# Value products of two attention layers with high and low parts of V side by side in one weight tile, and a new order of the work around them

## The chip, the cores and the metric

One core of one Trainium2 chip runs the whole program. The metric is the device time of one execution in microseconds (us). The engines are TensorE (PE), VectorE (DVE), ScalarE (ACT), GpSimd (POOL) and SyncE (SP), which issues the transfers.

## What is computed

Two cross-attention layers, one after the other, on 8 x 1024 tokens of width 512, with 16 heads of 32 and a context of 64 rows for each of the 8 batches; all in float32.

```python
# layer 0
q, k, v = x @ Wq + bq, ctx @ Wk + bk, ctx @ Wv + bv          # split in 16 heads
out = softmax(q @ k.T / sqrt(32)) @ v                        # 64 keys
x = x + out @ Wo + bo
x = x + gelu(x @ W1 + b1) @ W2 + b2                          # 512 -> 2048 -> 512
# layer 1
Q, K, V = relu(x @ Wq.T + bq), relu(ctx @ Wk.T + bk), relu(ctx @ Wv.T + bv)
out = softmax(masked(Q @ K.T / sqrt(32)), causal) @ V        # the first 64 tokens of a batch are masked causally
x = layer_norm(out + x) * gamma + beta
```

## The kernel before

**Precision.** Each product of two float32 matrices is made of three products of `F32R` operands: a number is split into a high part (a copy rounded to F32R) and a low part (the rest), and hi x hi, hi x lo and lo x hi are summed in PSUM. Copies to the high part are ACT's; the subtractions that give the low part are DVE's, or POOL's where the source is in SBUF.

**Tiles.** The tokens are cut into 16 tiles of 512; activations lie with features on the 128 partitions, in C = 4 chunks, and tokens along the free side (N = 512). A batch has two tiles, u = 0 and u = 1. Tile numbers 0 to 15 are the first phase (layer 0 and the first half of its MLP), 16 to 31 the second (the second half of the MLP, then layer 1). x after the MLP's first half passes through DRAM between the phases.

**The order.** Each engine has its program written out by hand (`opening`, `body` through `over_periods`, `closing`), and semaphores join them. One `body(second, a, m)` runs the attention of tile a beside the MLP of tile m: 15 bodies in either phase hold both (a = 1 to 15 and 16 to 30), two more hold only an MLP, tile 0's attention is in `opening` and tile 31's in `closing`. On PE a body is eight `first` (12 matmuls each, W1), eight `then` (12 each, W2), four `queries` (12 each), four `score` (12 matmuls of 256 columns), four `turn` (8 transposes of probabilities), four `values`, and in the first phase four `project` (12 each, Wo), in the second four `turn_out` (4 transposes each). `first` and `then` write the two PSUM banks of `mlp` in turn, `queries`, `values`, `project` and `turn_out` the two banks of `acc`.

**The values.** For chunk c (four heads) the transposed probabilities `pT_hi` and `pT_lo` (L624, L942) hold two halves e, with the 64 keys of two heads each. `v_hl` holds V's high and low part as separate weight tiles, in which only the columns of the two heads of e are filled. PE's `values` (L1335) makes six matmuls a chunk, all into the bank `acc[:, c % 2]`:

```python
for e in range(2):
    for part, x in ((0, pT_hi), (0, pT_lo), (1, pT_hi)):
        mm = pe.matmul(acc[:, c % 2], v_hl[:, part, c, e], x[:, c % 2, e], ...)
```

In the first phase ACT copies the bank to `xo_hi` (L630) and DVE subtracts for `xo_lo` (L956), both needed by `project`; in the second one DVE instruction adds the bank to `x_res` (L953). Chunk c + 2 waits until chunk c is read; chunk c + 1 has a bank of its own.

**Around them.** ACT in the second half of a body: `exps(a, 3)` (L599), a table load, `gelu` 4 (L650) and its high part `g_hi` (L656), `gelu` 5, `high_probs(a, 2)`, `gelu` 6, `high_probs(a, 3)`, `gelu` 7. DVE: `shift` (L912, L914: maximum and subtraction of a score tile), `add_mlp` (L889), `invert` (L923), `low_hidden` (L875: `g_lo`), `low_probs` (L942). POOL: `normalise` (L420), `low_hidden_in` (L425), `low_x2` (L433). PE's `turn` of chunk c waits until `pT_lo` of chunk c - 1 is made, `first` 5 for `add_mlp` 3, `first` 6 for `gelu` 4, `then` 4 for `low_hidden` 7 at its tenth matmul.

**The opening** also makes K and V of both layers (`kv_group`, two banks of `mlp`), splits them (`high_kv` L769, `low_kv` L505) and stores them in DRAM (`store_kv` L267); `high_kv(g)` waits until the store of g - 2 has landed.

## Time and profile before

| | |
|---|---|
| median of 3 runs (range) | 2574.99 us (2574.05 to 2580.88) |
| the profiled execution | 2578.15 us, span 2576.3 us |
| mean granted clock of TensorE | 0.994 of full speed |
| instructions | 33924 |

The span is the time between the first and the last instruction of the profiled execution; 1.85 us of its time lie around it. A row of a timeline begins with the start and the duration of one instruction (or of several alike, with xcount), and ends, where its engine was idle before it, with that time and what ended it. Matmuls overlap: the next one starts before the one before has ended.

### The profile page before, as it was taken

How to read it: one execution, taken by the hardware profiler on the slowest of the kernel's cores; microseconds unless marked ns; L12 is line 12 of the kernel's file. 1: busy time of each engine (PE TensorE's matmuls, PEld its weight loads, DVE VectorE, ACT ScalarE, POOL GpSimd, SP SyncE). 2: the span in 40 equal slices, each digit the busy share in tenths (PEclk: the TensorE clock that was granted, in tenths of full speed). 3: DMA queues.
4: the chain of work that ended last, by engine and by line, in shares of the span. 5: the costliest groups of instructions: out<-in, count | busy, mean ns of one | idle time of the engine just before them, and what ended most of it. 6: DMA issues, size and time to landing. Idle time of an engine off the chain costs nothing.

```text
span 2576.3 us, 33924 instructions
## 1 busy us (share of the span) xinstructions
PE 2509.3 (97%) x12360; PEld 2101.5 (82%) x12360; DVE 1352.5 (52%) x1936; ACT 1135.2 (44%) x1638; POOL 869.4 (34%) x605
## 2 busy tenths in 40 slices
PE   8899999999999999999999999999999999999996
PEld 7688888888888888888888888888888888888885
DVE  6455544555445554455432555555565655556566
ACT  5434333343333433334333454555445544554554
POOL 5421222212222122221202255444444554444445
PEclk9899999999999999999999999999999999999998
DMA  6602222022220222202243112121211112121200
GB/s 221 211 24 82 86 87 82 10 82 87 86 78 14 82 87 86 69 23 82 70 136 123 33 39 69 50 74 65 74 65 55 35 56 67 65 74 65 73 18 33
DMA packets 150937, 187.84 MB, mean 73 GB/s; under 512 B 58033, under 2 KB 66481, under 8 KB 150833
## 3 DMA queue, kind: packets, MB, share of 16 engines
q1 hardware_dynamic: 150832, 186.30, 21.9%
q8 instruction: 83, 1.36, 0.2%
q14 instruction: 22, 0.17, 0.0%
HBM read 110.25 MB, written 75.76 MB: 72 GB/s over the span
## 4 chain that ended last, share of the span: by engine, by line
PE 85%; DVE 7%; ACT 3%; issue 2%; POOL 1%; SPq 1%; DMA 1%; DVEq 0%; ACTq 0%
PE mlp L1233 26%; PE mlp L1255 23%; PE acc L1282 12%; PE acc L1365 7%; PE acc L1349 6%; PE turned L1332 4%; DVE row_max L912 2%; PE scores L1314 2%; DVE probs L914 2%; PE scores L1316 2%; PE scores L1318 2%; PE acc L1378 1%; ACT g_full L650 1%; ACT g_hi L656 1%; DVE pT_lo L942 1%
## 5 line engine op out<-in xcount | busy, mean ns | idle before, releaser
L420 POOL TENSOR_TENSOR probs<-probs,row_inv 128x1024 f32<-128x1024 f32 x126 | 240.3, 1907 | 747.8 <-DVE row_inv L935 532.2
L875 DVE TENSOR_TENSOR g_lo<-g_full,g_hi 128x512 fp32r<-128x512 f32 x256 | 212.4, 830 | 520.2 <-ACT g_hi L656 520.2
L650 ACT ACTIVATE g_full<-mlp,bias 128x512 f32<-128x512 f32 x256 | 176.3, 689 | 361.1 <-PE mlp L1233 360.9
L599 ACT ACTIVATE probs<-probs 128x1024 f32<-128x1024 f32 x126 | 133.5, 1060 | 355.3 <-DVE probs L914 355.3
L889 DVE TENSOR_TENSOR x_res<-mlp,x_res 128x512 f32<-128x512 f32 x192 | 132.2, 688 | 253.4 <-PE mlp L1255 253.4
L425 POOL TENSOR_TENSOR h_lo<-x_res,h_hi 128x512 fp32r<-128x512 f32 x64 | 82.5, 1290 | 419.0 <-ACT h_hi L642 419.0
L1233 PE MATMUL mlp<-h_hi,w1b_hi 128*128 128x512 f32 x512 | 204.9, 400 | 5.5 <-DVE x_res L889 5.5
L1282 PE MATMUL acc<-xo_hi,wq_hi 128*128 128x512 f32 x512 | 202.0, 395 | 3.5 <-DVE k_lo L1079 2.4
L1255 PE MATMUL mlp<-g_hi,w2b_hi 128*128 128x512 f32 x512 | 203.9, 398 | 0.3
L1233 PE MATMUL mlp<-h_hi,w1a_hi 128*128 128x512 f32 x512 | 202.1, 395 | 0.0
L1282 PE MATMUL acc<-xo_lo,wq_hi 128*128 128x512 f32 x512 | 200.3, 391 | 0.0
L1255 PE MATMUL mlp<-g_hi,w2a_hi 128*128 128x512 f32 x512 | 199.8, 390 | 0.3
L433 POOL TENSOR_TENSOR xo_lo<-x_res,xo_hi 128x512 fp32r<-128x512 f32 x64 | 82.8, 1294 | 347.5 <-ACT xo_hi L664 347.5
L1255 PE MATMUL mlp<-g_lo,w2b_hi 128*128 128x512 f32 x512 | 200.0, 391 | 0.0
L1255 PE MATMUL mlp<-g_hi,w2b_lo 128*128 128x512 f32 x512 | 200.0, 391 | 0.0
L1233 PE MATMUL mlp<-h_hi,w1b_lo 128*128 128x512 f32 x512 | 199.9, 390 | 0.0
L1233 PE MATMUL mlp<-h_lo,w1b_hi 128*128 128x512 f32 x512 | 199.7, 390 | 0.0
L1282 PE MATMUL acc<-xo_hi,wq_lo 128*128 128x512 f32 x512 | 199.7, 390 | 0.0
L1255 PE MATMUL mlp<-g_lo,w2a_hi 128*128 128x512 f32 x512 | 199.6, 390 | 0.0
L1233 PE MATMUL mlp<-h_hi,w1a_lo 128*128 128x512 f32 x512 | 199.5, 390 | 0.0
L1255 PE MATMUL mlp<-g_hi,w2a_lo 128*128 128x512 f32 x512 | 199.5, 390 | 0.0
L1233 PE MATMUL mlp<-h_lo,w1a_hi 128*128 128x512 f32 x512 | 199.4, 389 | 0.0
(176 smaller groups left out, 5896.3 us busy)
## 6 DMA issues: line engine op xcount, KB each, us to landing
x_in<-in_xT SPq DMA_DIRECT2D x16, 1024.0 KB, 7.1
x_res<-in_xT SPq DMA_DIRECT2D x16, 1024.0 KB, 12.6
x_hi_scratch<-h_hi SPq DMA_DIRECT2D x16, 1024.0 KB, 9.9
x_lo_scratch<-h_lo SPq DMA_DIRECT2D x16, 1024.0 KB, 11.6
y_scratch<-x_res SPq DMA_DIRECT2D x16, 1024.0 KB, 4.7
h_hi<-x_hi_scratch SPq DMA_DIRECT2D x16, 1024.0 KB, 5.4
h_lo<-x_lo_scratch SPq DMA_DIRECT2D x16, 1024.0 KB, 7.7
x_res<-y_scratch SPq DMA_DIRECT2D x16, 1024.0 KB, 5.3
```

Of the source, the lines that this page charges most:

```text
L420: pool.tensor_tensor(p3, p3, row_inv[:, c % 2].unsqueeze(2).to_broadcast([P, HEADS, S]), ALU.mult).then_inc(probs_ready, 1)
L433: pool.tensor_tensor(xo_lo[:, c], x_res[:, m.u, c], xo_hi[:, c], ALU.subtract).then_inc(x2_lo_made, 1)
L599: act.activation(probs_of(a, c), probs_of(a, c), ACT.Exp, scale=SCALE).then_inc(exp_made, 1)
L650: act.activation(g_full[:, j % 2], mlp[:, j % 2], ACT.Gelu_apprx_tanh, bias=b1[:, JH * second + j:JH * second + j + 1]).then_inc(gelu_made, 1)
L875: dve.tensor_tensor(g_lo[:, j % 4], g_full[:, j % 2], g_hi[:, j % 4], ALU.subtract).then_inc(g_lo_made, 1)
L889: dve.tensor_tensor(x, mlp[:, g % 2], x, ALU.add).then_inc(y_made, 1)
L1233: mm = pe.matmul(mlp[:, j % 2], w[:, j, c], x[:, c], start=(i == 0), stop=(i == 11))
L1255: mm = pe.matmul(mlp[:, g % 2], w[:, j, c * P:(c + 1) * P], x[:, jj], start=(i == 0), stop=(i == 11))
L1282: mm = pe.matmul(acc[:, c % 2], w[:, k, c * P:(c + 1) * P], x[:, k], start=(i == 0), stop=(i == 11))
L1332: mm = pe.transpose(turned[:, e, b * P:(b + 1) * P], probs_of(a, c)[:, at_col:at_col + P], ident[:])
L1349: mm = pe.matmul(acc[:, c % 2], v_hl[:, part, c, e], x[:, c % 2, e], start=(i == 0), stop=(i == 5))
L1365: mm = pe.matmul(acc[:, c % 2], w[:, k, c * P:(c + 1) * P], x[:, k], start=(i == 0), stop=(i == 11))
```

## The change

- `v_hl` becomes `v_cols`: for each chunk and half e one weight tile of 128 columns, in which one half holds the two heads' high part and the other half their low part (for e = 0 the high part is in the first 64 columns, for e = 1 in the last 64). One matmul by `pT_hi` and one by `pT_lo` then give hi products in 64 partitions of the bank and lo products in the other 64. `values` makes four matmuls a chunk, two into either bank of `acc` (in the last tile's odd chunks, of `mlp`). Every chunk now writes both banks.
- The halves are joined outside PE. ACT's `low_parts` copies the low half of either bank to `o_part` in the partitions of its high half. In the first phase DVE's `values` adds them into `o_full`, ACT's `values` copies that to `xo_hi`, and POOL's new `low_values` subtracts for `xo_lo`. In the second DVE's `add_banks` adds the high halves to `x_res` and `add_parts` adds `o_part`.
- The orders change: in both phases chunk 1 stands behind `first` 6 (in the first phase also behind the fourth turn, in the second ahead of it); in the first phase chunk 3 stands behind `then` 4, and all projections behind `then` 5. In the second phase `add_mlp` 3 stands ahead of `shift` 3, and `low_probs` ahead of `add_parts`.
- In the opening SP stores K of g = 8 and 9 ahead of the loads of x, and ACT's order changes.

The diff, cut to its core, with less indentation:

```diff
-v_hl = at("v_hl", [P, 2, C, 2, P], F32R, base + 88 * KB)
+v_cols = at("v_cols", [P, C, 2, P], F32R, base + 88 * KB)
+o_full = at("o_full", [P, 2, N], F32, base + 92 * KB)
+o_part = at("o_part", [P, 2, N], F32, base + 52 * KB)
 g_hi = at("g_hi", [P, 4, N], F32R, base + 96 * KB)
...
+def value_bank(a, e, c):
+    return mlp[:, e] if closes(a) and c % 2 else acc[:, e]
+
+def halves(e):
+    return slice(64 * e, 64 * e + 64), slice(64 - 64 * e, 128 - 64 * e)
+
 def kv_low_done(eng, g):
...
-                sp.dma_start(v_hl[g * S:(g + 1) * S, part, :, e,
-                                  (2 * e + g) * HD:(2 * e + g + 1) * HD].bitcast(F32),
+                col = (2 * (part ^ e) + g) * HD
+                sp.dma_start(v_cols[g * S:(g + 1) * S, :, e, col:col + HD].bitcast(F32),
                              src[e, g][:, part]).then_inc(v_loaded, 16)

...
     load_w1(0)
+    for g in range(8, 10):
+        store_kv(g)
     sp.wait_ge(x_lo_made, 4)
+    sp.dma_start(x_res[:, 0], x0_dram[:, :, columns(0)]).then_inc(res_loaded[0], 16)
     sp.dma_start(x_in[:], x0_dram[:, :, columns(1)]).then_inc(x_loaded, 16)
-    sp.dma_start(x_res[:, 0], x0_dram[:, :, columns(0)]).then_inc(res_loaded[0], 16)
     sp.dma_start(tri[:], io["tri"]).then_inc(tri_loaded, 16)
     sp.wait_ge(neg_made, 1)
     sp.dma_start(scratch["neg"], neg_all[:]).then_inc(neg_stored, 16)
-    for g in range(8, 10):
-        store_kv(g)
...
+
+def low_values(a, c):
+    pool.wait_ge(o_hi_made, 4 * a.n + c + 1)
...
+def low_parts(a, c):
+    if a is None:
+        return
+    n = 4 * a.n + c
+    act.wait_ge(v_ready, n + 1)
+    wait(act, v_added, 2 * n - 2)
+    for e in range(2):
+        rows, other = halves(e)
+        act.activation(o_part[rows, c % 2], value_bank(a, e, c)[other], ACT.Copy).then_inc(o_part_made, 1)
+
 def values(a, c):
     if a is None:
         return
-    act.wait_ge(v_ready, 4 * a.n + c + 1)
-    act.activation(xo_hi[:, c], acc[:, c % 2], ACT.Copy).then_inc(o_hi_made, 1)
+    act.wait_ge(v_added, 8 * a.n + 2 * c + 2)
+    act.activation(xo_hi[:, c], o_full[:, c % 2], ACT.Copy).then_inc(o_hi_made, 1)

 def hidden_in(a, c):
...
     high_probs(a, 1)
     exps(a, 3)
     gelu(second, m, 4)
+    low_parts(a, 0)
+    gelu(second, m, 5)
+    high_probs(a, 2)
     if not second:
         values(a, 0)
-    gelu(second, m, 5)
-    if not second:
-        values(a, 1)
-    high_probs(a, 2)
     gelu(second, m, 6)
+    low_parts(a, 1)
     high_probs(a, 3)
     gelu(second, m, 7)
+    low_parts(a, 2)
     if not second:
         if a is None:
             act.wait_ge(w2_loaded, 16 * JH)
             act.wait_ge(late_loaded, 16)
             act.wait_ge(m_ready, 8 * NT)
             split_high(wq1[0], wq1_raw, 1, wq1_hi_made)
+        values(a, 1)
         values(a, 2)
+        low_parts(a, 3)
         values(a, 3)
         for c in range(C):
             hidden_in(a, c)
             split_x(a.n + 1)
         return
     x2_high(m, 0)
+    low_parts(a, 3)
     x2_high(m, 1)
     outputs(a, 0)
     outputs(a, 1)
...
     rectify(10)
+    low_parts(a, 0)
     values(a, 0)
+    rectify(11)
+    high_probs(a, 2)
     high_kv(10, kv_masked, 3)
-    rectify(11)
+    low_parts(a, 1)
+    high_kv(11, kv_masked, 4)
     values(a, 1)
-    high_probs(a, 2)
-    high_kv(11, kv_masked, 4)
+    high_kv(12, kv_masked, 5)
+    high_probs(a, 3)
+    low_parts(a, 2)
     act.wait_ge(kvw_lo_made, 7)
     act.wait_ge(w1_loaded, 16 * JH)
     high_w1(0)
-    high_kv(12, kv_masked, 5)
-    high_probs(a, 3)
+    values(a, 2)
+    high_kv(13, kv_masked, 6)
+    low_parts(a, 3)
+    values(a, 3)
     high_w1(1)
-    high_kv(13, kv_masked, 6)
-    values(a, 2)
...
     high_probs(a, 1)
+    low_parts(a, 0)
     for b in range(QB):
         standardise(a.n - 1, b)
     high_probs(a, 2)
+    low_parts(a, 1)
     high_probs(a, 3)
+    low_parts(a, 2)
+    low_parts(a, 3)
     for b in range(QB):
...
         dve.tensor_tensor(pT_lo[:, c % 2, e], turned[:, e], pT_hi[:, c % 2, e],
                           ALU.subtract).then_inc(pT_lo_made, 1)

-def values(second, a, c):
-    if a is None:
-        return
-    if second:
-        if c == 0:
-            dve.wait_ge(sum_step, 3 * (a.n - NT) + 3)
-        dve.wait_ge(v_ready, 4 * a.n + c + 1)
-        x = x_res[:, a.u, c]
-        dve.tensor_tensor(x, acc[:, c % 2], x, ALU.add).then_inc(v_done, 1)
-    else:
-        dve.wait_ge(o_hi_made, 4 * a.n + c + 1)
-        dve.tensor_tensor(xo_lo[:, c], acc[:, c % 2], xo_hi[:, c], ALU.subtract).then_inc(v_done, 1)
+def values(a, c):
+    if a is None:
+        return
+    n = 4 * a.n + c
+    wait(dve, o_lo_made, n - 1)
+    for e in range(2):
+        rows, other = halves(e)
+        dve.wait_ge(o_part_made, 2 * n + e + 1)
+        dve.tensor_tensor(o_full[rows, c % 2], acc[rows, e], o_part[rows, c % 2], ALU.add).then_inc(v_added, 1)
+
+def add_banks(a, c):
+    if a is None:
+        return
+    n = 4 * a.n + c
+    x = x_res[:, a.u, c]
+    if c == 0:
+        dve.wait_ge(sum_step, 3 * (a.n - NT) + 3)
+    dve.wait_ge(v_ready, n + 1)
+    for e in range(2):
+        rows, other = halves(e)
+        dve.tensor_tensor(x[rows], value_bank(a, e, c)[rows], x[rows], ALU.add).then_inc(v_added, 1)
+
+def add_parts(a, c):
+    if a is None:
+        return
+    n = 4 * a.n + c
+    x = x_res[:, a.u, c]
+    dve.wait_ge(v_added, 2 * n + 2)
+    dve.wait_ge(o_part_made, 2 * n + 2)
+    dve.tensor_tensor(x, x, o_part[:, c % 2], ALU.add).then_inc(v_done, 1)

 def add_attention(a, c):
     if a is None:
     invert(second, a, 2)
     add_mlp(second, m, 2)
     low_probs(a, 1)
+    if second:
+        add_mlp(second, m, 3)
     shift(second, a, 3)
-    add_mlp(second, m, 3)
+    if not second:
+        add_mlp(second, m, 3)
     invert(second, a, 3)
     if a is None and not second:
         split_low(w1[1][0], w1[1][1], w1_raw[1], 2, w1_hi_made, w1_lo_made, 2)
     low_hidden(m, 4)
-    values(second, a, 0)
-    low_hidden(m, 5)
-    values(second, a, 1)
-    low_probs(a, 2)
-    low_hidden(m, 6)
-    low_probs(a, 3)
-    low_hidden(m, 7)
     if not second:
-        values(second, a, 2)
-        values(second, a, 3)
+        values(a, 0)
+        low_hidden(m, 5)
+        low_probs(a, 2)
+        low_hidden(m, 6)
+        values(a, 1)
+        low_probs(a, 3)
+        low_hidden(m, 7)
+        values(a, 2)
         add_mlp(second, m, 4)
-        add_attention(a, 0)
-        add_attention(a, 1)
+        values(a, 3)
         add_mlp(second, m, 5)
-        add_attention(a, 2)
-        add_attention(a, 3)
+        for c in range(C):
+            add_attention(a, c)
         add_mlp(second, m, 6)
         add_mlp(second, m, 7)
         if a is None:
             split_low(wq1[0], wq1[1], wq1_raw, 1, wq1_hi_made, wq1_lo_made, 0)
         return
-    values(second, a, 2)
+    add_banks(a, 0)
+    low_hidden(m, 5)
+    low_probs(a, 2)
+    add_parts(a, 0)
+    low_hidden(m, 6)
+    add_banks(a, 1)
+    low_probs(a, 3)
+    add_parts(a, 1)
+    low_hidden(m, 7)
+    add_banks(a, 2)
+    add_parts(a, 2)
     add_mlp(second, m, 4)
-    values(second, a, 3)
+    add_banks(a, 3)
+    add_parts(a, 3)
     add_mlp(second, m, 5)
     add_mlp(second, m, 6)
     block_stats(a, 0)
...
     low_probs(a, 1)
-    values(True, a, 0)
+    add_banks(a, 0)
+    add_parts(a, 0)
     invert(True, a, 3)
-    values(True, a, 1)
     low_probs(a, 2)
+    add_banks(a, 1)
+    add_parts(a, 1)
     low_probs(a, 3)
-    values(True, a, 2)
-    values(True, a, 3)
+    add_banks(a, 2)
+    add_parts(a, 2)
+    add_banks(a, 3)
+    add_parts(a, 3)
     for b in range(QB):
         dve.wait_ge(out_copied, 4 * (NT - 1) + b + 1)
         dve.bn_stats(stats[:, b], out_last[:, b]).then_inc(stats_made, 1)
...
         pe.wait_ge(v_loaded, 128 * a.half + 128)
-    if c < 2:
-        pe.wait_ge(q_read, n + 3)
+    if c == 0:
+        pe.wait_ge(q_read, n + 4)
+    elif closes(a):
+        if c == 1:
+            pe.wait_ge(shifted, 4 * a.n + 4)
+        else:
+            pe.wait_ge(v_added, 2 * n - 2)
+            pe.wait_ge(o_part_made, 2 * n - 2)
     else:
-        pe.wait_ge(v_done, n - 1)
-    i = 0
+        pe.wait_ge(v_added, 2 * n)
+        if second:
+            pe.wait_ge(o_part_made, 2 * n)
     for e in range(2):
-        for part, x in ((0, pT_hi), (0, pT_lo), (1, pT_hi)):
-            mm = pe.matmul(acc[:, c % 2], v_hl[:, part, c, e], x[:, c % 2, e], start=(i == 0), stop=(i == 5))
-            i += 1
+        bank = value_bank(a, e, c)
+        pe.matmul(bank, v_cols[:, c, e], pT_hi[:, c % 2, e], start=True, stop=False)
+        mm = pe.matmul(bank, v_cols[:, c, e], pT_lo[:, c % 2, e], start=False, stop=True)
     mm.then_inc(v_ready, 1)

 def project(a, c):
...
     if c == 0:
-        pe.wait_ge(v_done, n + 4)
+        pe.wait_ge(v_added, 2 * n + 8)
     if c >= 2:
         pe.wait_ge(x1_made, n - 1)
     hi, lo = wo
     i = 0
     for k in range(C):
+        if c == 0:
+            pe.wait_ge(o_lo_made, n + k + 1)
         for w, x in ((hi, xo_hi), (hi, xo_lo), (lo, xo_hi)):
             mm = pe.matmul(acc[:, c % 2], w[:, k, c * P:(c + 1) * P], x[:, k], start=(i == 0), stop=(i == 11))
             i += 1
...
     if b == 0:
-        pe.wait_ge(v_done, 4 * a.n + 4)
+        pe.wait_ge(v_done, 4 * (a.n - NT) + 4)
     if b >= 2:
...
     first(second, m, 5)
-    values(second, a, 1)
     turn(second, a, 2)
     first(second, m, 6)
+    if second:
+        values(second, a, 1)
     turn(second, a, 3)
+    if not second:
+        values(second, a, 1)
     first(second, m, 7)
     values(second, a, 2)
     if not second:
+        then(second, m, 4)
         values(second, a, 3)
-        then(second, m, 4)
-        project(a, 0)
-        project(a, 1)
         then(second, m, 5)
-        project(a, 2)
-        project(a, 3)
+        for c in range(C):
+            project(a, c)
         then(second, m, 6)
...
```

The opening's orders on POOL, DVE and PE follow ACT's in the same way; `v_cols` is set to zero by POOL as `v_hl` was.

## Rows read from the trace of the kernel before

**Rows 1.** page, part 1: busy us, share of span, instructions

```profile
PE 2509.3 (97%) x12360; PEld 2101.5 (82%) x12360; DVE 1352.5 (52%) x1936; ACT 1135.2 (44%) x1638; POOL 869.4 (34%) x605
```

**Rows 2.** groups by form, PE, L1349: xcount | busy us, mean ns

```profile
L1349 PE MATMUL acc<-pT_hi,v_hl 128*128 128x512 f32 x512 | 177.2, 392 | 3.8 <-DVE pT_lo L942 3.8
...
L1349 PE MATMUL acc<-pT_lo,v_hl 128*128 128x512 f32 x256 | 99.9, 390 | 0.0
```

**Rows 3.** chain of work in a first-phase body: start us, us, what

```profile
962.45 1.36 PE acc L1349 x6
963.81 2.72 PE mlp L1233 x12
...
967.90 0.87 PE turned L1332 x8
...
975.13 2.72 PE acc L1349 x12
```

**Rows 4.** waits of PE: us in total, times, longest us

```profile
PE scores L1314 <- ACT scores L607: 14.1, 16, 1.0
PE turned L1332 <- DVE pT_lo L942: 11.7, 1, 11.7
...
PE mlp L1233 <- DVE x_res L889: 5.5, 8, 0.7
```

**Rows 5.** timeline of ACT, first phase: start us, us, operation

```profile
968.43 1.08 ACT L624 ACTIVATE pT_hi<-turned 128x512 fp32r<-128x512 f32 x2
...
975.17 0.69 ACT L650 ACTIVATE g_full<-mlp,bias 128x512 f32<-128x512 f32 x1 [1.28 <-PE mlp L1233]
975.89 0.63 ACT L656 ACTIVATE g_hi<-g_full 128x512 fp32r<-128x512 f32 x1
976.53 0.60 ACT L630 ACTIVATE xo_hi<-acc 128x512 fp32r<-128x512 f32 x1
```

**Rows 6.** timeline of DVE, first phase

```profile
976.56 0.69 DVE L875 TENSOR_TENSOR g_lo<-g_full,g_hi 128x512 fp32r<-128x512 f32 x1 [1.72 <-ACT g_hi L656]
977.17 0.69 DVE L956 TENSOR_TENSOR xo_lo<-acc,xo_hi 128x512 fp32r<-128x512 f32 x1
```

**Rows 7.** timeline of POOL, first phase

```profile
985.04 1.29 POOL L425 TENSOR_TENSOR h_lo<-x_res,h_hi 128x512 fp32r<-128x512 f32 x1 [20.57 <-ACT h_hi L642]
```

**Rows 8.** timeline of PE, second phase

```profile
1531.04 0.39 PE L1349 MATMUL acc<-pT_hi,v_hl 128*128 128x512 f32 x1
```

**Rows 9.** timeline of PE, second phase, later in the same body

```profile
1549.21 0.39 PE L1255 MATMUL mlp<-g_hi,w2b_hi 128*128 128x512 f32 x1
```

**Rows 10.** timeline of ACT, the same body of the second phase

```profile
1531.69 1.06 ACT L599 ACTIVATE probs<-probs 128x1024 f32<-128x1024 f32 x1 [4.05 <-DVE probs L914]
1532.77 1.28 ACT L650 ACT_TABLE_LOAD   x1
1534.07 0.69 ACT L650 ACTIVATE g_full<-mlp,bias 128x512 f32<-128x512 f32 x1
```

**Rows 11.** timeline of DVE, the same body

```profile
1531.58 0.68 DVE L889 TENSOR_TENSOR x_res<-mlp,x_res 128x512 f32<-128x512 f32 x1
...
1535.45 1.58 DVE L875 TENSOR_TENSOR g_lo<-g_full,g_hi 128x512 fp32r<-128x512 f32 x1 [0.95 <-ACT g_hi L656]
```

**Rows 12.** timeline of POOL, the same body

```profile
1534.58 1.91 POOL L420 TENSOR_TENSOR probs<-probs,row_inv 128x1024 f32<-128x1024 f32 x1 [2.51 <-DVE row_inv L932]
```

**Rows 13.** timeline of ACT, opening

```profile
80.50 0.63 ACT L769 ACTIVATE kv_hi<-kv_full 128x512 fp32r<-128x512 f32 x1 [11.30 <-DMA k_scratch<-kv_lo]
```

**Rows 14.** timeline of SP's queue, opening: issues of transfers

```profile
67.81 0.78 SPq L305 DMA_DIRECT2D x_in<-in_xT  x1
...
71.71 0.48 SPq L267 DMA_DIRECT2D k_scratch<-kv_lo  x1
```

**Rows 15.** a stretch of the opening: busy us, PEclk, DMA share, GB/s

```profile
78.00:82.00 4.00, 0.00 (x0) 0.00 (x0) 0.00 (x0) 1.50 (x3) 0.80 (x1) 0.50 1.05 406
```

**Rows 16.** timeline of DVE, closing

```profile
2562.74 0.69 DVE L953 TENSOR_TENSOR x_res<-acc,x_res 128x512 f32<-128x512 f32 x1 [1.16 <-PE acc L1349]
```

More of the change, by code:

```diff
@@ L192, in build_layers @@
         pT_hi_made, pT_lo_made = sem("pT_hi_made"), sem("pT_lo_made")
-        v_ready, v_done, o_hi_made = sem("v_ready"), sem("v_done"), sem("o_hi_made")
+        v_ready, v_added, v_done = sem("v_ready"), sem("v_added"), sem("v_done")
+        o_part_made, o_hi_made, o_lo_made = sem("o_part_made"), sem("o_hi_made"), sem("o_lo_made")
         w_ready, x1_made = sem("w_ready"), sem("x1_made")
@@ L421, in normalise @@
                                    ALU.mult).then_inc(probs_ready, 1)
+            def low_values(a, c):
+                pool.wait_ge(o_hi_made, 4 * a.n + c + 1)
+                pool.tensor_tensor(xo_lo[:, c], o_full[:, c % 2], xo_hi[:, c], ALU.subtract).then_inc(o_lo_made, 1)
             def low_hidden_in(a, c):
@@ L532, in opening @@
                 normalise(a, 3)
+                low_values(a, 0)
                 low_kv(10)
+                low_values(a, 1)
                 low_kv(11)
                 low_kv(12)
+                low_values(a, 2)
+                low_kv(13)
+                low_values(a, 3)
                 pool.wait_ge(kv_ready, 12)
@@ L816, in opening @@
                 high_w1(0)
-                high_kv(12, kv_masked, 5)
-                high_probs(a, 3)
+                values(a, 2)
+                high_kv(13, kv_masked, 6)
+                low_parts(a, 3)
+                values(a, 3)
                 high_w1(1)
-                high_kv(13, kv_masked, 6)
-                values(a, 2)
-                values(a, 3)
                 high_kv(14, kv_masked, 7)
@@ L1140, in opening @@
                 invert(False, a, 3)
-                values(False, a, 0)
-                values(False, a, 1)
+                values(a, 0)
                 mask_keys(11)
                 low_probs(a, 2)
+                values(a, 1)
                 sum_values(12)
                 low_probs(a, 3)
+                values(a, 2)
+                sum_values(13)
+                values(a, 3)
                 dve.wait_ge(kv_ready, 12)
@@ L1149, in opening @@
                 dve.tensor_tensor(w1[0][1][:, 0:4], w1_raw[0][:, 0:4], w1[0][0][:, 0:4], ALU.subtract).then_inc(w1_lo_made, 1)
-                sum_values(13)
-                values(False, a, 2)
-                values(False, a, 3)
                 sum_values(14)
@@ L1423, in body @@
                 if not second:
+                    then(second, m, 4)
                     values(second, a, 3)
-                    then(second, m, 4)
-                    project(a, 0)
-                    project(a, 1)
                     then(second, m, 5)
-                    project(a, 2)
-                    project(a, 3)
+                    for c in range(C):
+                        project(a, c)
                     then(second, m, 6)
@@ L1505, in opening @@
                 kv_group(11)
+                turn(False, a, 2)
                 values(False, a, 1)
-                turn(False, a, 2)
                 kv_group(12)
                 turn(False, a, 3)
+                values(False, a, 2)
                 kv_group(13)
-                values(False, a, 2)
                 values(False, a, 3)
```

4 lines of the change are left out of this document (2 added, 2 removed).

## The prediction, made before the changed kernel ran

> **What bounds the kernel now.** I read the engines' busy time first: PE is busy for 97% of the span, DVE for 52%, ACT for 44%, POOL for 34% [rows 1]. Then PE's groups: line 1349, the value products, has 512 + 256 = 768 matmuls, 24 for each of 32 tiles, of 390 to 392 ns each [rows 2]. That duration is not what one is worth, since matmuls overlap. The chain of waits shows the worth: six value matmuls take 1.36 us, twelve take 2.72, twelve of W1 take 2.72 [rows 3], so one is 0.227 us. Last, PE's waits: over the whole run they are small and few [rows 4], so in the bodies PE sets the time, and each matmul less shortens it unless a new wait takes its place.
>
> **1. Matmuls removed.** 6 become 4 a chunk: 8 less a tile, 8 x 0.227 = 1.81 us, 58 us in 32 tiles. 1.81 is the most that one body can give by this. The rest of the sum is what of it new waits eat. I walk through both bodies with T = 0 at the first value matmul. Block lengths: four value matmuls 0.91, a `first` or `then` 2.72, a turn 0.87 [rows 3].
>
> **2. First phase, 15 bodies.** PE: values 0 to 0.9, `first` 5 to 3.6, turn 2 to 4.5, `first` 6 to 7.2, turn 3 to 8.1, values 1 to 9.0, `first` 7 to 11.7, values 2 to 12.6, `then` 4 to 15.4, values 3 to 16.3, `then` 5 to 19.0, projections.
> Work added beside it, for each chunk: two copies on ACT (0.60 for one out of PSUM, 1.08 for two alike [rows 5]), two additions on DVE in place of one subtraction, a copy of `o_full` on ACT (0.63 by the `g_hi` row [rows 5]), a subtraction on POOL (1.29 [rows 7]). The additions are 0.69 each; the next instruction starts 0.61 after one without a wait [rows 6]. Half-height instructions are not in this trace. I bound them: 64 partitions take no longer than 128, so 0.69; the start of the next between 0.61 (as above) and 0.72, the duration plus the 0.03 that the next takes when it must wait for the one before, as `g_hi` does behind `g_full` [rows 5]. I take 0.72 for the second half and for what follows it, since these write other partitions than the instruction before.
> The tight places:
> - Values 3 needs both additions of chunk 2. `first` 7 ends at 11.8; gelu, `g_hi` (1.35) to 13.2; `g_lo` from 13.2, additions from 13.8 and 14.5, done at 15.2. Needed at 15.4: slack 0.2.
> - Values 2 (11.7) needs chunk 1's: copies 9.1 to 10.2, additions to 10.9. Slack 0.8.
> - Turn 3 (7.2, second half 7.7) needs `low_probs` 2: gelu 5 to 5.0, `pT_hi` to 6.1, `pT_lo` 6.4 and 7.1. Slack 0.6.
> - The first projection starts at 19.0 and reads `xo_lo` 3 with its tenth matmul, 21.1: copies to 17.5, addition 18.2, `xo_hi` 18.9, POOL 20.2. Slack 0.9.
>
> So nothing is exposed: 15 x 1.81 = 27.2 us. Had each body lost 0.3 at values 3, it would be 22.7.
>
> **3. Second phase, 15 bodies.** DVE goes from one instruction a chunk to three, ACT gains two, and chunk 1 stands ahead of turn 3. `add_mlp` 3 moves ahead of `shift` 3: `first` 5 no longer waits for it (5.5 us at 8 places, once for each causally masked tile [rows 4]), but `shift` 3 ends 0.60 later, as `add_mlp` takes 0.68 [rows 11] less the overlap, and with it `exps` 3, which started at 1531.69, the table load and gelu 4, which started at 1534.07 [rows 10]; T = 0 is 1531.04 [rows 8].
> PE: values 0 to 0.9, `first` 5 to 3.65, turn 2 to 4.5, `first` 6 to 7.25, then values 1, which needs both additions of chunk 0. `g_lo` 4 stands ahead of them; it took 1.58 us against 0.69 elsewhere [rows 6, 11], from 1535.45 to 1537.03, while POOL normalised until 1536.49 [rows 12]. All of this moves by 0.60, so `g_lo` ends at T = 6.6, the additions at 7.2 and 7.9. Values 1 starts at 7.95: 0.7 lost. Behind the additions DVE does `g_lo` 5 and `pT_lo` 2, done at 9.25 and 9.85; turn 3 could have started at 8.85: 0.55 lost. After that the chain has slack (values 3 some 0.2 to 0.4, `turn_out` 0 about 0.1), and `then` 5 starts at 17.55 where it did at 1549.21 - 1531.04 = 18.17 [rows 8, 9]. A body gives 0.6. In a masked tile gelu 4 is later against PE, by 0.8 at `first` 6, and the wait of 0.7 that goes at `first` 5 [rows 4] balances that: 0.55. Together 15 x 0.6 = 9 us. With a start every 0.61 it would be 0.8 a body, 12 us; with all stalls hidden 27 + 5.5; with another 0.6 exposed, nothing.
> The rows show `g_lo` stretched only where it overlaps POOL's instruction. The Trainium skill states the same in "SBUF — State Buffer", Who interferes with whom: a VectorE instruction with two SBUF inputs is blocked by a GpSimd one that reads SBUF, and one with at most one SBUF input is not. By that `add_parts`, both of whose inputs are in SBUF, can be held by `low_x2` 0 at the end, and v_done would come within 0.1 us of its need.
> No instruction here starts in other partitions than its predecessor, so no row shows a changeover. The Trainium skill, "VectorE: DVE Perf Modes", Two Vector instructions with no wait between them, says that one whose operands start in another 32-partition quadrant is held until all before it have finished. By that rule the second phase gives 9 us, without it 12.
>
> **4. Opening.** PE waits 11.7 us once for `pT_lo` [rows 4]; behind that stands ACT, idle 11.30 until the K store of g = 8 had landed [rows 13]. SP issued it at 71.71, behind the loads of x [rows 14], and the transfers were at their full rate (406 GB/s) while PE was idle, its clock at 0.50 of full [rows 15], which is 1.2 of 2.4 GHz. The change issues two stores ahead of 2 MB of x, some 5 us of transfer at that rate, and lets `high_probs` 2 pass ahead. The block then moves on: `high_probs` 3 now stands behind `high_kv` 12, which waits for store 10, issued late behind x and W2. Between 1.8 (tile 0's own eight matmuls) and 14 (the whole wait and the matmuls) I take 5, nearer the low end because the same bytes are in the queue.
>
> **5. Closing.** No MLP covers tile 31. Its last `x_res` addition started at 1.16 us after the one before ended, waiting for PE [rows 16]; after it two half additions and `add_parts` stand where one stood, with a third of them covered by fewer matmuls: +1.2 us, between 0.5 and 2.5.
>
> **Sum.** -27.2 - 9 - 5 + 1.2 = -40 us. The profiled execution's 2578.15 (span 2576.3 and 1.85 around it) becomes 2538; the median of the runs is 3.2 lower, so on it 2535.
>
> **Rivals.**
> - A, all hidden: the second phase's waits are shorter than I walk, or the opening's wait goes whole. 27.2 + 32.7 + 10 - 1 = 69, so about 2506. For it: gaps of tenths, estimated. Against it: `g_lo` 4 with POOL's lengthening is in the row. 0.10.
> - B, the slacks of 0.2 give way: the first phase loses 0.6 a body and the second gives nothing: 27.2 - 9 + 5 - 1.2 = 22, about 2553; worse cases to 2567. For it: each chunk writes both banks, so no chunk is evacuated behind the next. 0.11.
> - C, slower: evacuation is exposed. If at chunks 1, 2 and 3 PE had to sit out the two copies and the last addition (1.08 + 0.69), 5.3 us a body against 1.81: +3.5 x 30 = +105, about 2680. It decides from 1.9 us a body; a `first`, turn or `then` stands before each chunk, which speaks against it. 0.04.
> - D, no gain: PE's bodies are paced by another engine, so that the removed matmuls become waits. DVE and ACT at 52% and 44% [rows 1] speak against it. Within 0.3%. 0.03.
>
> **Numbers.** My case has 0.72. Its best ends are 27.2 + 12 + 14 - 0.5 = 53, or 2522; its worst 22.7 + 3 (0.2 a body) + 1.8 - 2.5 = 25, or 2550. The range 2518 to 2553 adds what an estimate in tenths may miss and half of B, and leaves A out. A measurement of this kernel can tell 0.3%, about 7.7 us. Faster 0.93, same 0.03, slower 0.04.
>
> **What would show it.** L1349's successor with 512 matmuls; first-phase bodies 1.8 us shorter without new waits of PE; in the second phase waits of values 1 and turn 3 for DVE of about 0.7 and 0.5 us, and none at `first` 5; `g_lo` 4 still stretched; the opening's wait under 8 us, now ahead of values 3. First-phase waits for `v_added` at values 3, over 0.6 us a body, would make it B; a second phase without DVE waits, A.

## The result and the profile after

The changed kernel takes 2564.6 us (median of 5 runs, 2563.27 to 2566.0) against 2576.19 for the kernel before, a ratio of 0.9954 with a 95% interval of 0.9942 to 0.9965. It is faster, by 12 us. I had forecast 40, and the slow end of my range, 2553, lies 11.6 us below the measured time. The profiled execution's span fell from 2576.3 to 2561.4 us, by 14.9.

The page of the changed kernel, first its span, then its part 1; the row of before is [rows 1]:

```profile
span 2561.4 us, 34311 instructions
...
PE 2470.5 (96%) x12104; PEld 2049.4 (80%) x12104; DVE 1490.8 (58%) x2128; ACT 1288.7 (50%) x1894; POOL 952.4 (37%) x669
```

The 256 matmuls are gone, and DVE has 192 instructions more, ACT 256, POOL 64. PE's busy time fell by 39 us, the span by 15. So 24 of the 39 us that PE no longer is busy became new idle time of PE, and its waits show some of it (us in total, times, longest):

```profile
PE acc L1431 <- DVE o_full L994: 11.7, 2, 7.3
PE acc L1431 <- issue: 9.4, 15, 0.6
PE acc L1462 <- DVE x_res L1015: 8.4, 16, 4.4
...
PE mlp L1308 <- ACT g_full L679: 5.1, 8, 0.6
PE turned L1407 <- DVE pT_lo L983: 4.4, 15, 0.3
```

L1431 is `values`, L1462 `turn_out`, L1308 `first`, L1407 `turn`. The 15 waits are one in each body of the second phase. The 11.7 of [rows 4] for `pT_lo`, one wait in the opening, is now 11.7 for `o_full`, in two waits.

**Where the time went, by body.** The first matmul of `first` 0 marks a body's start. PE's timeline of before at five such places (start us, us, operation), two of the first phase and three of the second:

```profile
918.64 0.39 PE L1233 MATMUL mlp<-h_hi,w1a_hi 128*128 128x512 f32 x1
...
999.45 0.39 PE L1233 MATMUL mlp<-h_hi,w1a_hi 128*128 128x512 f32 x1
...
1486.76 0.39 PE L1233 MATMUL mlp<-h_hi,w1b_hi 128*128 128x512 f32 x1
...
1559.17 0.39 PE L1233 MATMUL mlp<-h_hi,w1b_hi 128*128 128x512 f32 x1
...
1634.44 0.39 PE L1233 MATMUL mlp<-h_hi,w1b_hi 128*128 128x512 f32 x1
```

and of the changed kernel:

```profile
901.24 0.39 PE L1308 MATMUL mlp<-h_hi,w1a_hi 128*128 128x512 f32 x1
...
980.43 0.39 PE L1308 MATMUL mlp<-h_hi,w1a_hi 128*128 128x512 f32 x1
...
1461.39 0.39 PE L1308 MATMUL mlp<-h_hi,w1b_hi 128*128 128x512 f32 x1
...
1534.05 0.39 PE L1308 MATMUL mlp<-h_hi,w1b_hi 128*128 128x512 f32 x1
...
1609.64 0.39 PE L1308 MATMUL mlp<-h_hi,w1b_hi 128*128 128x512 f32 x1
```

A first-phase body went from 80.81 to 79.19 us. An unmasked body of the second went from 72.41 to 72.66, a masked one from 75.27 to 75.59: they became longer, with eight matmuls less. These bodies lie early in the phase; later unmasked ones take 72.47 before and 72.80 after, later masked ones 75.29 and 75.60, and the experiments below are compared with the later ones. From the same marks over the whole run:

| part | forecast, us saved | measured |
|---|---|---|
| opening, to the first body | 5 | 1.5 (109.83 to 108.33), of which 0.9 is scatter (experiments 8 and 9) |
| 15 bodies, first phase | 27.2 | 24.1 |
| 15 bodies, second phase | 9 | -4.6 |
| closing | -1.2 | -6.1 |
| sum | 40 | 14.9 |

**One body of the second phase.** PE, in the same kind of body as [rows 8, 9]; T counts, as in the prediction, from the first value matmul, here 1505.66:

```profile
1505.66 0.39 PE L1431 MATMUL acc<-pT_hi,v_cols 128*128 128x512 f32 x1
...
1513.69 0.47 PE L1431 MATMUL acc<-pT_hi,v_cols 128*128 128x512 f32 x1 [0.62 <-issue]
...
1515.18 1.16 PE L1407 MATMUL turned<-ident,probs 128*128 128x128 f32 x8 [0.34 <-DVE pT_lo L983]
...
1523.65 0.39 PE L1330 MATMUL mlp<-g_hi,w2b_hi 128*128 128x512 f32 x1
...
1526.75 1.09 PE L1462 MATMUL acc<-ident,x_res 128*128 128x128 f32 x8 [0.20 <-DVE x_res L1015]
```

ACT beside it (compare [rows 10]):

```profile
1506.92 1.06 ACT L618 ACTIVATE probs<-probs 128x1024 f32<-128x1024 f32 x1 [4.65 <-DVE probs L955]
1508.00 1.28 ACT L679 ACT_TABLE_LOAD   x1
1509.30 0.69 ACT L679 ACTIVATE g_full<-mlp,bias 128x512 f32<-128x512 f32 x1
1510.02 0.63 ACT L685 ACTIVATE g_hi<-g_full 128x512 fp32r<-128x512 f32 x1
1510.67 1.21 ACT L653 ACTIVATE o_part<-acc 64x512 f32<-64x512 f32 x2
...
1524.03 0.63 ACT L693 ACTIVATE xo_hi<-x_res 128x512 fp32r<-128x512 f32 x1 [2.29 <-DVE x_res L930]
1524.69 1.21 ACT L653 ACTIVATE o_part<-acc 64x512 f32<-64x512 f32 x2
```

DVE (compare [rows 11]):

```profile
1503.82 0.68 DVE L930 TENSOR_TENSOR x_res<-mlp,x_res 128x512 f32<-128x512 f32 x1
...
1510.68 1.58 DVE L916 TENSOR_TENSOR g_lo<-g_full,g_hi 128x512 fp32r<-128x512 f32 x1 [0.95 <-ACT g_hi L685]
1512.19 1.40 DVE L1006 TENSOR_TENSOR x_res<-acc,x_res 64x512 f32<-64x512 f32 x2
1513.62 0.69 DVE L916 TENSOR_TENSOR g_lo<-g_full,g_hi 128x512 fp32r<-128x512 f32 x1
1514.34 1.29 DVE L983 TENSOR_TENSOR pT_lo<-turned,pT_hi 128x512 fp32r<-128x512 f32 x2
...
1526.00 0.69 DVE L1015 TENSOR_TENSOR x_res<-x_res,o_part 128x512 f32<-128x512 f32 x1 [0.69 <-ACT o_part L653]
```

The chain is the one that I walked: `exps` 3, table load, gelu 4, `g_lo` 4 drawn out to 1.58 us, two half additions, and only then values 1, at T = 8.03 (forecast 7.95). The label "issue" on PE's wait hides that: the additions ended at 1513.59, and values 1 started at 1513.69. Two half additions take 1.40 us, the second starting 0.72 after the first, as I took it. What I had not seen is behind that. `then` 5 started at T = 17.99, not at 17.55, and `turn_out` 0 waits for `add_parts` 3, the last DVE row, whose copies stand behind `x2_high` 0 on ACT. From `then` 5 to `turn_out` 0 it is 3.10 us here and 3.18 in later bodies, where it was 2.73 before.

**The first phase** shows one such place, values 3. DVE's additions of chunk 2, and PE:

```profile
958.83 1.41 DVE L994 TENSOR_TENSOR o_full<-acc,o_part 64x512 f32<-64x512 f32 x2
```

```profile
960.38 0.47 PE L1431 MATMUL acc<-pT_hi,v_cols 128*128 128x512 f32 x1
```

The additions ended at 960.24; the last matmul of `then` 4 had started at 960.02, so that values 3 could have begun at 960.25, and it began at 960.38.

### The profile page after: what moved, and what is told of

It reads as the page before. It is cut to its first block, busy times and chain, and to the rows that moved or that the text cites. A ratio compares the mean times of both kernels' runs of the same rounds, so it can differ in the third digit from the quotient of the medians.

```text
span 2561.4 us, 34311 instructions
## 1 busy us (share of the span) xinstructions
PE 2470.5 (96%) x12104; PEld 2049.4 (80%) x12104; DVE 1490.8 (58%) x2128; ACT 1288.7 (50%) x1894; POOL 952.4 (37%) x669
## 4 chain that ended last, share of the span: by engine, by line
PE 72%; DVE 13%; ACT 7%; issue 5%; POOL 1%; DMA 1%; SPq 0%; DVEq 0%; ACTq 0%
PE mlp L1308 22%; PE mlp L1330 18%; PE acc L1357 12%; PE acc L1449 7%; PE turned L1407 3%; DVE row_max L953 3%; DVE probs L955 3%; PE scores L1389 2%; DVE x_res L1006 2%; DVE pT_lo L983 2%; ACT g_full L679 2%; ACT g_hi L685 1%; PE scores L1391 1%; PE scores L1393 1%; PE acc L1431 1%
## 5 line engine op out<-in xcount | busy, mean ns | idle before, releaser
L1308 PE MATMUL mlp<-h_hi,w1b_hi 128*128 128x512 f32 x512 | 204.2, 399 | 5.1 <-ACT g_full L679 5.1
L1308 PE MATMUL mlp<-h_hi,w1a_hi 128*128 128x512 f32 x512 | 200.5, 392 | 0.0
L1308 PE MATMUL mlp<-h_hi,w1b_lo 128*128 128x512 f32 x512 | 199.9, 390 | 0.0
L1308 PE MATMUL mlp<-h_hi,w1a_lo 128*128 128x512 f32 x512 | 199.6, 390 | 0.0
L1308 PE MATMUL mlp<-h_lo,w1b_hi 128*128 128x512 f32 x512 | 199.5, 390 | 0.0
L1308 PE MATMUL mlp<-h_lo,w1a_hi 128*128 128x512 f32 x512 | 199.3, 389 | 0.0
L964 DVE TENSOR_REDUCE row_sum<-probs 128x16 f32<-128x1024 f32 x126 | 153.5, 1218 | 75.6 <-ACT probs L618 75.6
```

Source lines behind the costliest of these rows:

```text
L964: dve.tensor_reduce(row_sum[:, c % 2], p3, AX_X, ALU.add).then_inc(sum_made, 1)
L1308: mm = pe.matmul(mlp[:, j % 2], w[:, j, c], x[:, c], start=(i == 0), stop=(i == 11))
```

## The experiments

Each is an edit of the changed kernel, but for the first. Body lengths are read off the marks as above, unmasked and masked. A ratio is to the kernel before, run beside the experiment, with the 95% interval in brackets; the changed kernel's is 0.9954 (0.9942 to 0.9965).

**1. before_four_matmuls**: what removed matmuls are worth with no new work beside them.

```diff
-    for part, x in ((0, pT_hi), (0, pT_lo), (1, pT_hi)):
-        mm = pe.matmul(acc[:, c % 2], v_hl[:, part, c, e], x[:, c % 2, e], start=(i == 0), stop=(i == 5))
+    for part, x in ((0, pT_hi), (0, pT_lo)):
+        mm = pe.matmul(acc[:, c % 2], v_hl[:, part, c, e], x[:, c % 2, e], start=(i == 0), stop=(i == 3))
```

> The kernel before with four value matmuls a chunk in place of six, all in one bank as before; V's low part times the high probabilities is left out. Nothing else changes. Theory: a removed matmul is worth its 0.227 us, so 256 of them give 58 us, about 2518 us or a ratio of 0.977, and each first-phase body is 1.81 us shorter. Rival: removed matmuls turn into waits even without any new work on the other engines; then the ratio stays above 0.99.

2531.44 us, ratio 0.9823 (0.981 to 0.9837). First-phase bodies are 78.97 us, 1.84 less: the 0.227 us a matmul holds. Bodies of the second phase are 71.18 and 74.0, only 1.3 less, and PE's waits say why:

```profile
PE mlp L1233 <- DVE x_res L889: 10.7, 15, 1.2
```

That was 5.5 us at 8 places [rows 4]: with two matmuls less ahead of `first` 5, `add_mlp` 3 is late for it in all bodies. So even with no evacuation added the second phase had 1.3 us a body to give, in this order of the work, and the whole about 45 us, not 58.

**2. no_low_halves_second**: no copies of the low halves and no `add_parts` in the second phase, and none of PE's waits for them.

```diff
 def low_parts(a, c, second=False):
+    if second:
+        return
...
 def add_parts(a, c):
-    dve.wait_ge(v_added, 2 * n + 2)
-    dve.wait_ge(o_part_made, 2 * n + 2)
-    dve.tensor_tensor(x, x, o_part[:, c % 2], ALU.add).then_inc(v_done, 1)
```

> The changed kernel with ACT's copies of the low halves and DVE's add_parts left out in the second phase (the low products are then missing from its output); first phase unchanged. Theory: the second phase lost its gain to the evacuation work; without the copies high_probs 2 and gelu 5 come 1.2 us earlier, but the two half additions still stand behind the stretched g_lo 4, so values 1 still waits some 0.6 us while turn 3 and turn_out 0 don't: 0.8 to 1.0 us a body and 4 to 5 us in the closing, about 2545 us. Rival: the loss lies with the two-bank layout of PE's own instructions; then bodies of the second phase stay at 72.8 and 75.6 us and only the closing gains.

2553.36 us (ratio 0.9909, 0.9894 to 0.9924). Bodies 72.40 and 75.23, 0.4 shorter than the changed kernel's, half of what I expected; values 1 still waits, by 9.9 us in total, now without any work on the low halves:

```profile
PE acc L1423 <- DVE x_res L1004: 9.9, 15, 0.7
```

What is gained lies all at the end: from `then` 5 to `turn_out` 0 it is 2.75 us in place of 3.18, and `turn_out` 0 takes 0.79 in place of 0.85. So the wait of values 1 comes neither from the copies nor from the third addition; the half additions behind `g_lo` 4 are left. The closing is 4.5 us shorter than the changed kernel's.

**3. add_mlp3_behind_shift3**: the move of `add_mlp` 3 taken back.

```diff
-    if second:
-        add_mlp(second, m, 3)
     shift(second, a, 3)
-    if not second:
-        add_mlp(second, m, 3)
+    add_mlp(second, m, 3)
```

> The changed kernel with add_mlp 3 behind shift 3 again in the second phase. Theory: exps 3, the table load, gelu 4 and g_lo 4 come 0.6 us earlier; in the unmasked bodies values 1 and turn 3 wait 0.6 us less, so these seven give about 0.5 us each, and in the masked ones first 6 loses its wait of 0.64 for gelu 4 but first 5 waits 1.1 us for add_mlp 3; together 2560 to 2566 us. Rival: the waits are set by the additions alone; then the unmasked bodies stay at 72.8 us and the masked ones are 0.7 us longer, about 2570 us.

2554.86 us, ratio 0.9911 (0.9897 to 0.9924); the intervals don't overlap that of the changed kernel. Bodies 72.23 and 75.00, 0.57 and 0.6 shorter, the masked ones too, which I had not expected. The wait at `first` 5 is back (10.7 us, 15 times), and yet the move had cost more than it gave: 0.58 x 15 = 9 us.

**4. normalise3_held**: POOL's `normalise` 3 kept off `g_lo` 4.

```diff
     if a is not None:
+        pool.wait_ge(g_lo_made, 8 * m.n + 5)
         normalise(a, 3)
```

> The changed kernel with one wait more: in the second phase POOL's normalise of chunk 3 waits until g_lo of gelu 4 is made, so that they don't overlap. Theory: g_lo 4 takes 0.69 in place of 1.58 us, values 1 no longer waits and turn 3 waits less; 0.7 to 0.9 us for each of 15 bodies, about 2552 us. Turn 3 doesn't need the probabilities before, they come at about 1.9 us after g_lo 4. Rival: g_lo 4 is long for another reason; then nothing moves, or turn 3 waits for POOL and the kernel is slower.

2559.45 us, ratio 0.9929 (0.9916 to 0.9943). `g_lo` 4 takes 0.69 and values 1 no longer waits:

```profile
1512.44 0.69 DVE L917 TENSOR_TENSOR g_lo<-g_full,g_hi 128x512 fp32r<-128x512 f32 x1 [0.95 <-ACT g_hi L686]
...
1515.05 0.69 DVE L917 TENSOR_TENSOR g_lo<-g_full,g_hi 128x512 fp32r<-128x512 f32 x1 [0.60 <-ACT g_hi L686]
```

but a body gains 0.3, not 0.8, for turn 3 now waits 0.85:

```profile
PE turned L1408 <- DVE pT_lo L984: 12.7, 15, 0.9
```

`pT_lo` 2 also hangs on ACT, which makes gelu 5 and `high_probs` 2 behind gelu 4 and two copies: the second row is `g_lo` 5, ahead of `pT_lo` 2 on DVE, waiting 0.60 for ACT. Two chains end close to each other; removing one leaves the other.

**5. banks_ahead_of_invert3**: experiment 3, and the first additions moved into DVE's gap before `invert` 3.

```diff
     shift(second, a, 3)
     add_mlp(second, m, 3)
+    if second:
+        add_banks(a, 0)
     invert(second, a, 3)
...
-    add_banks(a, 0)
     low_hidden(m, 5)
```

> The changed kernel with two moves on DVE in the second phase: add_mlp 3 behind shift 3 again, and add_banks 0 behind it, ahead of invert 3, where DVE waits for exps 3; the additions no longer stand behind gelu 4 and the stretched g_lo 4. Theory: values 1 then waits for nothing, turn 3 still for pT_lo 2, up to 0.4 us, as ACT makes high_probs 2 behind the copies and gelu 5; masked bodies keep the wait for add_mlp 3 at first 5. Bodies fall by 0.6 us more than with add_mlp 3 alone (72.2 and 75.0 us) to 71.6 and 74.4, about 2546 us. Rival: the copies on ACT end last for values 1 as well; then it stays near 2555 us.

2551.34 us, ratio 0.9904 (0.9888 to 0.9919). Bodies 71.89 and 74.68, 0.3 less than with `add_mlp` 3 alone where I expected 0.6; neither values 1 nor turn 3 waits. By bodies it is 0.9 better than the changed kernel, 14 us in 15.

**6. v1_behind_turn3**: chunk 1 behind turn 3, as in the first phase.

```diff
-    if second:
-        values(second, a, 1)
     turn(second, a, 3)
-    if not second:
-        values(second, a, 1)
+    values(second, a, 1)
```

> The changed kernel with values 1 behind turn 3 in the second phase, as in the first phase. Theory: turn 3 then waits for pT_lo 2, which DVE still makes behind the additions of chunk 0, some 1.2 us in place of 0.62 + 0.34, and copies and high_probs 3 come later; bodies the same within 0.3 us, 2560 to 2570 us. Rival: the place of values 1 is itself what costs, since it waits for additions that turn 3 doesn't need; then the bodies are 0.4 us or more shorter, below 2558 us.

2594.28 us, ratio 1.0059 (1.0045 to 1.0073): slower than the kernel before. Bodies 75.3 and 78.1, 2.5 longer. I had this wrong: values 1 is cover for turn 3. Without it turn 3 waits 2.11 us (31.2 in total), values 1 then stands behind instead of inside that wait, and the clock falls. Three stretches around that wait (length, busy us of PE, PEld, DVE, ACT and POOL, PEclk, DMA share, GB/s):

```profile
1515.00:1517.00 2.00, 0.94 (x5) 0.44 (x3) 1.94 (x4) 1.97 (x5) 0.00 (x0) 1.00 0.23 49
1517.00:1519.00 2.00, 0.94 (x5) 0.98 (x6) 1.97 (x4) 1.31 (x3) 0.00 (x0) 0.79 0.02 4
1519.00:1521.00 2.00, 2.00 (x9) 1.71 (x8) 0.71 (x2) 0.00 (x0) 0.00 (x0) 0.50 0.00 0
```

PE was busy for less than half of the first two stretches, and the granted clock went from 2.4 to 1.2 GHz (0.50) while it did the turn and values 1. From its start to the next block, turn 3 takes 1.51 us there and values 1 1.85. In the first body of the phase, which waits 2.13 us at the same place, they take 0.92 and 1.00 and the clock stays at full speed. So it does in the last three bodies; a masked one of these:

```profile
2306.43 0.39 PE L1308 MATMUL mlp<-h_hi,w1b_hi 128*128 128x512 f32 x1
...
2382.95 0.39 PE L1308 MATMUL mlp<-h_hi,w1b_hi 128*128 128x512 f32 x1
```

It takes 76.52 us, where a masked body with the slower stretch takes 78.1 and one of the changed kernel 75.6. So 1.6 of the 2.5 us is the slower clock, in 11 of the 15 bodies, and 0.9 is the longer wait, which values 1 no longer fills, in all of them.

**7. sums_ahead_of_low_probs**: `add_parts` ahead of `low_probs`.

```diff
-    low_probs(a, 2)
     add_parts(a, 0)
+    low_probs(a, 2)
```

(and the same for 1 and 3)

> The changed kernel with add_parts 0 and 1 ahead of low_probs 2 and 3 in the second phase. Theory: pT_lo 2 comes 0.6 us later and turn 3 waits as much more, so that each of 15 bodies is 0.6 us longer, about 9 us above the changed kernel. Rival: pT_lo 2 is bound by ACT's high_probs 2 and the additions fit ahead of it; then nothing moves.

2573.4 us, ratio 0.9988 (0.9979 to 0.9997). Bodies 73.4 and 76.2, 0.6 longer, as expected, with 13.4 us of waits for `pT_lo` at the turns.

**8. stores_behind_x** and **9. all_four_moves**, both on the opening; the second is one move, whatever its label says. The first gives SP the order of before the change:

```diff
     load_w1(0)
-    for g in range(8, 10):
-        store_kv(g)
     sp.wait_ge(x_lo_made, 4)
...
     sp.dma_start(scratch["neg"], neg_all[:]).then_inc(neg_stored, 16)
+    for g in range(8, 10):
+        store_kv(g)
```

In it x is also loaded in the old order, `x_in` ahead of `x_res`. The second moves stores 10 and 11:

```diff
-    sp.dma_start(w2a_raw[0][:], w2v[:, 0:4]).then_inc(w2a_loaded[0], 16)
-    for g in range(10, 13):
+    for g in range(10, 12):
         store_kv(g)
+    sp.dma_start(w2a_raw[0][:], w2v[:, 0:4]).then_inc(w2a_loaded[0], 16)
+    store_kv(12)
```

> The changed kernel with SP's order of the opening as before the change: x_in and x_res ahead of the stores of g = 8 and 9. Theory: ACT's high_kv 10 waits again until about 80 us, its copy of chunk 1 and all behind it come 5 us later, and store 10 lands later too; the first body starts 3 to 5 us later than the 108.3 us of the changed kernel, about 2568 us. Rival: the opening is held by store 10 behind x and W2 in both orders; then the first body starts within 1 us of 108.3.

> The changed kernel with, in the opening, SP's stores of g = 10 and 11 ahead of the first load of W2 (the label's name notwithstanding, this is the opening's move alone). Theory: ACT's high_kv 12 no longer waits 7.6 us, as store 10 no longer queues behind W2; values 3 and the projections come some 4 us earlier, the first body starts at 103 to 105 us. Rival: the first body's start is set by POOL's chain (w1_lo, h_lo, xo_lo) or by transfers in either order; then it stays at 106 to 111 us, where the same opening has started it in seven kernels.

The first body starts at 106.37 and 107.31 us; the ratio of experiment 8 is 0.9943 (0.993 to 0.9957), which can't be told from the change, and experiment 9 ran once, in 2561.55 us. The changed kernel's own opening, in its profile and those of experiments 2 to 7 and 10, starts the first body at 106.8 to 110.7. But much of that scatter is older than the stores. One early copy on ACT in the changed kernel, and the same one in experiment 9:

```profile
32.18 0.63 ACT L802 ACTIVATE kv_hi<-kv_full 128x512 fp32r<-128x512 f32 x1 [2.85 <-DVE kv_full L1158]
```

```profile
35.13 0.63 ACT L803 ACTIVATE kv_hi<-kv_full 128x512 fp32r<-128x512 f32 x1 [2.85 <-DVE kv_full L1159]
```

From this copy to the first body it is 76.8 us in the kernel before (75.4 in experiment 1, with eight matmuls less), 75.3 to 76.8 in the eight profiles with the changed opening, 74.6 in experiment 8, 72.2 in experiment 9 and 74.8 in experiment 11, which has the same opening as 9. So experiment 8's order is not 3 to 5 us slower, as I expected, but 0.7 us faster than the fastest of the eight, on one profile. Experiment 9's is 3.1 and 0.5 faster than the fastest of the eight, on two profiles. The wait that the change moved is in ACT's row

```profile
85.01 0.63 ACT L802 ACTIVATE kv_hi<-kv_full 128x512 fp32r<-128x512 f32 x1 [7.64 <-DMA k_scratch<-kv_lo]
```

for `high_kv` 12, where it was `high_kv` 10 [rows 13]. With stores 10 and 11 ahead of W2 it is 3.85 us in experiment 9 and 5.61 in experiment 11, and PE's wait ahead of values 3 is 2.48 and 5.18 in place of 7.25.

**10. closing_early_affine**: the layer norm of tile 30 moved out of the way of the last tile's products; on ACT as shown, and on POOL `affine` 0 and 1 behind `normalise` 1 and 2.

```diff
+    standardise(a.n - 1, 0)
+    standardise(a.n - 1, 1)
     exps(a, 2)
     high_probs(a, 0)
+    standardise(a.n - 1, 2)
+    standardise(a.n - 1, 3)
...
     low_parts(a, 0)
-    for b in range(QB):
-        standardise(a.n - 1, b)
```

> The changed kernel with the closing's standardise and affine (ACT and POOL, the layer norm of the tile before) moved ahead, into gaps before the value products of the last tile. Theory: the closing lost 6 us because high_probs 2 stands behind 2.9 us of standardise and the copies, and because add_parts, with two SBUF inputs, is stretched to 1.35 to 1.42 us by POOL's affine; both go, 3 to 5 us less in the closing, about 2560.5 us. Rival: the closing pays for the number of instructions behind the last product alone; then it gains under 1 us.

2564.18 us, ratio 0.9947 (0.9934 to 0.9961), not to be told from the change. In the trace the closing is 2 us shorter, below what I expected. In the changed kernel DVE's rows there are

```profile
2543.02 1.35 DVE L1015 TENSOR_TENSOR x_res<-x_res,o_part 128x512 f32<-128x512 f32 x1
2544.40 1.41 DVE L1006 TENSOR_TENSOR x_res<-mlp,x_res 64x512 f32<-64x512 f32 x2
2545.84 1.42 DVE L1015 TENSOR_TENSOR x_res<-x_res,o_part 128x512 f32<-128x512 f32 x1
```

with POOL busy without a gap, and `turn_out` waits 4.4 us for the last of them; in experiment 10 it waits 2.2. The additions that read PSUM keep their 1.41.

**11. second_phase_and_closing**: experiments 5, 9 and 10 together, and on ACT

```diff
-    x2_high(m, 0)
     low_parts(a, 3)
+    x2_high(m, 0)
```

> All moves together on the changed kernel: add_mlp 3 behind shift 3 and add_banks 0 ahead of invert 3, ACT's copies of chunk 3 ahead of x2_high 0, the closing's layer norm early, stores 10 and 11 ahead of W2. Theory: bodies of 71.9 and 74.7 us less the 0.37 us that turn_out 0 and what follows lose now, so 71.5 and 74.3; the closing 2 us shorter, more where add_parts 3 comes sooner; together 2540 to 2546 us, a ratio of 0.986 to 0.988 to the kernel before. Rival: x2_high 0 late makes the next body's queries 0 wait for xo_lo 0; then it is no better than 2550 us.

2540.41 us, ratio 0.9858 (0.9843 to 0.9873): it beats both kernels. Its `first` 0 at three such marks of the second phase:

```profile
1531.23 0.39 PE L1311 MATMUL mlp<-h_hi,w1b_hi 128*128 128x512 f32 x1
...
1605.49 0.39 PE L1311 MATMUL mlp<-h_hi,w1b_hi 128*128 128x512 f32 x1
...
1676.95 0.39 PE L1311 MATMUL mlp<-h_hi,w1b_hi 128*128 128x512 f32 x1
```

74.26 and 71.46 us, some 0.4 less than in experiment 5: the wait at `turn_out` is gone. That is within 0.3 us a body of experiment 1, which had no evacuation to pay.

## Why the prediction was wrong

**Step 1, the matmul's worth, held** as a mechanism: 1.84 us a tile where nothing else changes (experiment 1).

**Step 2, first phase: mechanism right, size 24.1 against 27.2.** The 1.84 became 1.60. What differs between a body of the changed kernel and one of experiment 1 is values 3: `then` 4 ahead of it takes 2.86 for 2.72, and values 3 itself 1.00 for 0.91. I gave it a slack of 0.2. The additions that it needs were done at 15.39 after the first value matmul, not at 15.2, just when it could have started, and it started 0.13 late. (Values 1 takes 1.00 too, but as the block behind a turn, and `first` 7, which was that block before, takes 0.1 less.)

**Step 3, second phase, is the step that failed**: "A body gives 0.6". It gave -0.31, and this is 14 of the missing 25 us. The stalls that I walked were all there, in size: by their starts values 1 came 0.78 late where I had 0.7, and turn 3 0.50 where I had 0.55. (PE's waits of 0.62 and 0.34 are less, as the profile counts them from the end of a matmul, and matmuls overlap.) What was wrong:
- From values 1 on I walked clean block lengths (2.72, 0.91, 0.87) and reached `then` 5 at 17.55 for 17.99. Of the 0.44, 0.08 is values 1 itself, 0.2 is turn 3 and `first` 7 behind it, which take 0.92 and 2.85, and 0.16 is `then` 4 and values 3, which take 2.79 and 1.00: here too the additions of the chunk before ended only 0.1 before values 3. The same walk over the kernel before gives 18.06 where 18.17 was measured, so that 0.1 of the 0.44 is the habit of clean lengths and 0.3 is new.
- I gave `turn_out` 0 a slack of 0.1 and no price. It waits 0.20 and, with the block before it, costs 0.37 against a block of 2.73. Experiment 11 gives this back.
- The move of `add_mlp` 3 I priced at about nothing. It costs 0.58 a body (experiment 3), masked or not.

The first two make -0.2 of the forecast 0.6 (0.6 - 0.44 - 0.37); `turn_out` 0 itself takes 0.06 more, and this body lost 0.25. In later bodies the place ahead of `turn_out` 0 costs 0.08 more, which gives the 0.31 to 0.33. The third isn't a further term: the earlier addition delays the same chain, so it is part of the same lateness, and the runs don't divide it.

**Step 4, opening, 5 forecast.** The place of the new wait was right: `high_kv` 12 behind store 10, ahead of values 3. It was 7.25 us on PE in this profile and 5.5 to 7.9 in the others with the same opening, within the 8 that I gave as a sign. What the step leaves out is a second new wait, at values 1:

```profile
71.64 0.47 PE L1431 MATMUL acc<-pT_hi,v_cols 128*128 128x512 f32 x1 [4.45 <-DVE o_full L994]
```

As every chunk writes both banks, values 1 needs the additions of chunk 0; the copies for these stand on ACT behind a `rectify` that waits 3.37 us for POOL, and the additions on DVE behind a row sum. The two waits make the 11.7 that the one of before had [rows 4]. Counted from the common copy of experiment 8, the first body comes 0.6 us earlier than before, and the eight profiles scatter by 1.5: no gain of 5 is left.

**Step 5, closing, 5 us off.** I counted the last three additions and left out that ACT's `high_probs` 2 stands behind copies and the layer norm, that `add_banks` and `add_parts` of chunk 2 also stand ahead of the last ones (the last products had ended at 2542.92, and the additions of chunk 3 start at 2544.40), and that `add_parts` meets POOL. Experiment 10 gives 2 of it, experiment 2 gives 4.5; the two overlap, and the runs don't divide the 5 among the three causes.

**The rivals.** A fell: with the 256 matmuls gone and no work added, experiment 1 still gave 45 us and not 69. B came near in time, in its worse cases, and was wrong in place: of the slacks in the first phase that of values 3 gave way, but it cost some 0.2 a body and not 0.6, and the second phase gave less than nothing. The mechanism of C, evacuation exposed at chunk 1, is what happened in the second phase, mostly at chunk 1 and at a smaller price: a body that 1.81 us of matmuls left became 0.31 longer, so new waits and longer blocks took 2.1 of it where C had 5.3. The kernel is over the line once values 1 stands behind turn 3 (experiment 6).

**The pages.** By the Trainium skill, "SBUF — State Buffer", Who interferes with whom, a VectorE instruction with two SBUF inputs contends with a GpSimd one that reads SBUF, and one with a single SBUF input does not. The traces agree: `g_lo` and `add_parts`, with two, are drawn out beside POOL (1.58, 1.35, 1.42 us), `add_banks`, with one, is not (1.40 and 1.41 a pair everywhere). By the Trainium skill, "VectorE: DVE Perf Modes", Two Vector instructions with no wait between them, an instruction that starts in another quadrant of 32 partitions than those before it waits until they have finished. The traces agree here too: the second half starts 0.72 after the first, where full-height ones start 0.60 apart.
